# Attention of a two-layer kernel: the next batch's first score group before the turned maxima, and slots of four heads with one key chunk

## What was changed

The first score group of the next batch is issued ahead of the turned maxima, which move from bank 0 to bank 6; the later groups come one slot earlier, and the maxima `mx` get a second buffer. A slot now holds four heads with one chunk of 128 keys in place of two heads with both chunks. The last query chunks are turned in slots 3 and 4 and in bank 7. On ScalarE the normalisation of the last batch but one moves behind the copy of the last batch's sums.

```diff
         texp_i = sb("texp_i", [P, NT], I32)
         slot = sb("slot", [P, C])
         slot_i = sb("slot_i", [P, C], U32)
-        mx = sb("mx", [P, CB, NH])
+        mx = sb("mx", [P, 2, CB, NH])
         MS = sb("MS", [P, CB, 2, SPLIT, NH], F16)
         MT = sb("MT", [P, S], F16)
         rden = sb("rden", [P, CB, NH])
...
-        HEADS_AT = {0: 3, 1: 4, 2: 5, 6: 6, 7: 7}
+        HEADS_AT = {0: 3, 1: 4, 2: 5, 3: 6, 4: 7}
         lgT = XN[0:E0, 0:4, :].rearrange("p c d -> p (c d)")
...
         def head_bank(c):
-            return 6 + c % 2 if c < 3 else (7 if c < 6 else 6)
+            return 6 if c in (0, 2) else 7
         def heads(ap, w):
...
                 act.wait_ge(s_mtr, b + 1)
                 if b:
                     act.wait_ge(s_st, b * HP)
-                nc.scalar.copy(MT[:], ps[:, 0, :].bitcast(F16)[:, 0:S]).then_inc(s_mt, 1)
+                nc.scalar.copy(MT[:], ps[:, 6, :].bitcast(F16)[:, 0:S]).then_inc(s_mt, 1)
             def sums_out(b, g):
...
                         tail(b - 2, 2)
                     if b and r == 3:
                         tail(b - 1, 0)
-                    if b and r == 7:
+                    if r == 7 and 0 < b < B - 1:
                         tail(b - 1, 1)
                     if b == B - 2 and r in (4, 5):
                         split_weights(U0S + r - 4)
                 if b + 1 < B:
                     row_maxima(b + 1)
                 sums_out(b, 1)
+            tail(B - 2, 1)
             tail(B - 2, 2)
             hidden_silu(N0)
             tail(B - 1, 0)
...
                 c2, q = r // (NH // 4), r % (NH // 4)
                 bank = 2 * (r % 2) if b == 0 else 0
                 dve.wait_ge(s_smm, n + 1)
-                nc.vector.tensor_reduce(mx[:, c2, 4 * q:4 * q + 4].rearrange("p (i two) -> p two i", two=2),
+                nc.vector.tensor_reduce(mx[:, b % 2, c2, 4 * q:4 * q + 4].rearrange("p (i two) -> p two i", two=2),
                                         ps[:, bank:bank + 2, :].rearrange("p a (i m) -> p a i m", i=2),
                                         AX.X, ALU.max).then_inc(s_smax, 1)
...
                 dve.wait_ge(s_smax, (b + 1) * SR)
                 for c2 in range(CB):
                     for a in range(2):
-                        ins = nc.vector.tensor_scalar(MS[:, c2, a, 0, :], mx[:, c2, :], -1.0, None, ALU.mult)
+                        ins = nc.vector.tensor_scalar(MS[:, c2, a, 0, :], mx[:, b % 2, c2, :], -1.0, None, ALU.mult)
                 step(ins)
                 for c2 in range(CB):
                     for a in range(2):
-                        ins = nc.vector.scalar_tensor_tensor(MS[:, c2, a, 1, :], mx[:, c2, :], -1.0,
+                        ins = nc.vector.scalar_tensor_tensor(MS[:, c2, a, 1, :], mx[:, b % 2, c2, :], -1.0,
                                                              MS[:, c2, a, 0, :], ALU.mult, ALU.subtract)
                 ins.then_inc(s_ms, 1)
...
             for r in range(SR // 2, SR):
                 score_max(0, r)
             max_operand(0)
+            score_max(1, 0)
             for b in range(B):
                 for r in range(HP):
-                    if b + 1 < B:
-                        score_max(b + 1, r)
+                    if b + 1 < B and r + 1 < SR:
+                        score_max(b + 1, r + 1)
                     if b >= 2 and r == 0:
                         tail(b - 2, 4)
                     if b >= 2 and r == 2:
...
                         attention_out(b, 0)
                 if b + 1 < B:
                     max_operand(b + 1)
+                if b + 2 < B:
+                    score_max(b + 2, 0)
             attention_out(B - 1, 1)
             tail(B - 1, 0)
             tail(B - 1, 1)
...
                 pe.wait_ge(s_qst, c + 1)
                 if c >= 2:
                     pe.wait_ge(s_qtc, c - 1 if c == 3 else c)
-                if c == 6:
-                    pe.wait_ge(s_oev, 1)
                 transposes(ps[:, head_bank(c), :], head_pieces(QS[c % 2]), ident_h, F16).then_inc(s_qtr, 1)
             def scores(b, r):
...
                         pe.wait_ge(s_smax, n - 1)
                 else:
                     pe.wait_ge(s_smax, n)
-                if b and r == 0:
-                    pe.wait_ge(s_mt, b)
                 if q == 0:
                     pe.wait_ge(s_qtc, b * CB + c2 + 1)
                 for h in range(4 * q, 4 * q + 4):
...
             def max_rows(b):
                 pe.wait_ge(s_ms, b + 1)
-                transposes(ps[:, 0, :], [MS[:, c2].rearrange("p a g h -> p (a g h)") for c2 in range(CB)],
+                if b:
+                    pe.wait_ge(s_oev, 2 * b - 1)
+                else:
+                    pe.wait_ge(s_qtc, 3)
+                transposes(ps[:, 6, :], [MS[:, c2].rearrange("p a g h -> p (a g h)") for c2 in range(CB)],
                            ident_h, F16).then_inc(s_mtr, 1)
             def scores_t(b, r):
...
                     pe.wait_ge(s_mt, b + 1)
                 if n >= 2:
                     pe.wait_ge(s_exp, n - 1)
-                for m in range(CB):
-                    for h in (2 * r, 2 * r + 1):
-                        o = ps[:, 2 + 2 * (n % 2) + h % 2, m * S:(m + 1) * S]
-                        nc.tensor.matmul(o, KT[rows(h), h // 2, (b * CB + m) * P:(b * CB + m + 1) * P],
-                                         QT[rows(h), h // 2, b * S:(b + 1) * S], start=True, stop=False)
-                        ins = nc.tensor.matmul(o, selh[rows(h), h, :], MT[rows(h), :], start=False, stop=True)
+                m = r % CB
+                for i in range(4):
+                    h = r // CB * 4 + i
+                    o = ps[:, 2 + 2 * (n % 2) + i % 2, i // 2 * S:(i // 2 + 1) * S]
+                    nc.tensor.matmul(o, KT[rows(h), h // 2, (b * CB + m) * P:(b * CB + m + 1) * P],
+                                     QT[rows(h), h // 2, b * S:(b + 1) * S], start=True, stop=False)
+                    ins = nc.tensor.matmul(o, selh[rows(h), h, :], MT[rows(h), :], start=False, stop=True)
                 ins.then_inc(s_st, 1)
             def values(b, r):
...
                     if b:
                         pe.wait_ge(s_oout, b)
                     else:
-                        pe.wait_ge(s_qtc, 6)
-                for h in (2 * r, 2 * r + 1):
-                    j = 32 * (h % 4)
-                    o = ps[j:j + 32, 6 + h // HP, (h // 4 % 2) * S:(h // 4 % 2 + 1) * S]
-                    for m in range(CB):
-                        ins = nc.tensor.matmul(o, V[:, b * CB + m, h * (DH + 1):h * (DH + 1) + 32],
-                                               PT[n % 2][:, h % 2, m, :], start=(m == 0), stop=(m == CB - 1))
+                        pe.wait_ge(s_qtc, C)
+                m = r % CB
+                for i in range(4):
+                    h = r // CB * 4 + i
+                    o = ps[32 * i:32 * i + 32, 6 + h // HP, (h // 4 % 2) * S:(h // 4 % 2 + 1) * S]
+                    ins = nc.tensor.matmul(o, V[:, b * CB + m, h * (DH + 1):h * (DH + 1) + 32],
+                                           PT[n % 2][:, i % 2, i // 2, :], start=(m == 0), stop=(m == CB - 1))
                 ins.then_inc(s_pv, 1)
             def turn_out(b, g):
...
             queries_turn(2)
             for r in range(SR // 2, SR):
                 scores(0, r)
+            scores(1, 0)
             max_rows(0)
             for b in range(B):
                 for r in range(HP):
                     scores_t(b, r)
-                    if b + 1 < B:
-                        scores(b + 1, r)
+                    if b + 1 < B and r + 1 < SR:
+                        scores(b + 1, r + 1)
                     if b and r == 1:
                         turn_out(b - 1, 1)
                     if r == 5:
...
                         tail(b - 1, r - 3)
                     if r:
                         values(b, r - 1)
+                if b + 2 < B:
+                    scores(b + 2, 0)
                 if b + 1 < B:
                     max_rows(b + 1)
                 values(b, HP - 1)
```

## What the kernel has to compute

```python
def _L1_xattn_ref(x, cond, wq, bq, wkv, bkv, wp, bp):
    NUM_HEADS = 16
    B, N, C = x.shape
    M = cond.shape[1]
    H = NUM_HEADS
    Dh = C // H
    q = _qdq(x) @ _qdq(wq).T + bq
    kv = cond @ wkv.T + bkv
    k, v = jnp.split(kv, 2, axis=-1)
    q = q.reshape(B, N, H, Dh)
    k = k.reshape(B, M, H, Dh)
    v = v.reshape(B, M, H, Dh)
    scale = 1.0 / np.sqrt(Dh)
    attn = jax.nn.softmax(jnp.einsum('bnhd,bmhd->bhnm', q, k) * scale, axis=-1)
    o = jnp.einsum('bhnm,bmhd->bnhd', attn, v).reshape(B, N, C)
    out = _qdq(o) @ _qdq(wp).T + bp
    return out
```

## Where the time went without the edit

| | before |
|---|---|
| median of 3 runs, us | 513.22 (512.92 to 516.47) |
| profiled execution, us | 514.01, span 512.3 |
| granted TensorE clock, mean | 0.922 |
| busy: PE / DVE / ACT / POOL, us | 392.2 / 296.7 / 187.3 / 173.2 |
| maxima, L1391 (x32), us | 38.7 busy, idle before them 19.7 |
| exponentials, L919 (x32), us | 32.8 busy, idle before them 22.9 |
| value matmuls, L1952 (x256), us | 34.5 busy, idle before them 2.4 |
| chain that ended last | PE 51%, DVE 26%, issue 7%, POOL 6%, DMA 5%, ACT 4% |

### Its profile

How to read it: one execution, slowest core, us unless ns; L and a number is a source line. 1 busy time by engine, 2 the same in 40 slices (tenths; PEclk the granted TensorE clock), 3 DMA queues, 4 the chain that set the end, 5 groups by cost and what they waited for, 6 DMA issues and landing times.

```text
span 512.3 us, 7305 instructions
## 1 busy us (share of the span) xinstructions
PE 392.2 (77%) x2252; PEld 267.6 (52%) x2252; DVE 296.7 (58%) x810; ACT 187.3 (37%) x376; POOL 173.2 (34%) x249
## 2 busy tenths in 40 slices
PE   2332699669999999814268978797788999999980
PEld 1221457458888878602134445354666565566660
DVE  3999448735566634798865587754784222222243
ACT  1761575614433332014247545555221111121210
POOL 9432553475555307777037010402032000000032
PEclk9999999969999999965569899999889999999995
DMA  7916820035556933331930400115402011111114
GB/s 232 305 60 198 255 72 2 0 104 165 165 148 156 130 105 92 104 102 46 414 127 1 165 0 2 32 33 183 146 31 83 9 51 44 41 42 41 32 57 129
DMA packets 46758, 52.54 MB, mean 103 GB/s; under 512 B 5017, under 2 KB 41633, under 8 KB 46722
## 3 DMA queue, kind: packets, MB, share of 16 engines
q1 hardware_dynamic: 42162, 39.62, 23.8%
q0 software_dynamic: 4560, 12.46, 10.1%
HBM read 38.83 MB, written 13.24 MB: 102 GB/s over the span
## 4 chain that ended last, share of the span: by engine, by line
PE 51%; DVE 26%; issue 7%; POOL 6%; DMA 5%; ACT 4%; POOLq 0%; DVEq 0%
PE ps L2062 10%; PE ps L1595 9%; PE ps L1801 8%; PE ps L2081 5%; DVE mx L1391 4%; PE ps L1817 4%; PE ps L1952 3%; POOL y L647 2%; PE ps L1610 2%; DVE X L1247 2%; PE ps L1611 2%; PE ps L1612 1%; DVE X L1269 1%; DVE stats L1015 1%; DMA CX<-in_ctx 1%
## 5 line engine op out<-in xcount | busy, mean ns | idle before, releaser
L2062 PE MATMUL ps<-WG,xtT 128*128 x120 | 58.1, 609 | 0.5 <-ACT xtT L955 0.5
L638 POOL DMA_INDIRECT x<-tokens,src_i x47 | 45.2, 962 | 30.7 <-PE ps L1595 26.1
L1801 PE MATMUL ps<-W,x0T 128*128 x188 | 50.2, 391 | 1.7 <-issue 1.7
L1391 DVE TENSOR_REDUCE mx<-ps 128x4 f32<-128x1024 f32 x32 | 38.7, 1221 | 19.7 <-PE ps L1909 19.6
L691 POOL DMA_INDIRECT XN<-expert_out,slot_i x8 | 7.7, 957 | 107.6 <-DMA expert_out<-yt 105.5
L1562 DVE TENSOR_TENSOR ht<-QC,ps 128x512 f32<-128x512 f32 x15 | 10.3, 688 | 54.1 <-ACT QC L964 54.1
L919 ACT ACTIVATE PT<-ps 128x1024 f32<-128x1024 f32 x32 | 32.8, 1027 | 22.9 <-PE ps L1931 22.8
L647 POOL DMA_INDIRECT y<-expert_out,slot_i x32 | 31.2, 976 | 27.4 <-DMA expert_out<-y 18.0
L1801 PEld LDWEIGHTS ps<-W,x0T 128*128 128x128 f32 x188 | 36.5, 196 | 7.0 <-issue 2.1
L1952 PE MATMUL ps<-PT,V 128*32 128x256 f32 x256 | 34.5, 389 | 2.4 <-DVE X L1434 1.2
L1328 DVE COPY h0T<-ps 128x128 f32<-128x128 f32 x47 | 13.7, 292 | 31.1 <-PE ps L1595 28.6
(11 more groups left out here) (313 smaller groups left out, 896.5 us busy)
## 6 DMA issues: line engine op xcount, KB each, us to landing
WG<-in_L_ffn_gate_up_proj SPq DMA_DIRECT2D x8, 1024.0 KB, 8.2
W<-in_L_ffn_we SPq DMA_DIRECT2D x48, 128.0 KB, 3.0
expert_out<-y SPq DMA_DIRECT2D x47, 128.0 KB, 2.2
WD<-in_L_ffn_down_proj SPq DMA_DIRECT2D x8, 512.0 KB, 8.1
dispatched<-QXT SPq DMA_DIRECT2D x1, 1920.0 KB, 8.3
xt<-dispatched SPq DMA_DIRECT2D x15, 128.0 KB, 2.1
expert_out<-yt SPq DMA_DIRECT2D x15, 128.0 KB, 1.7
CX<-in_ctx SPq DMA_DIRECT2D x1, 1024.0 KB, 5.9
```

What stands on the lines that cost most here:

```text
L638: nc.gpsimd.indirect_dma_start(out=x0[i % XBUF][:], out_offset=None, in_=xn_d.ap(), in_offset=bass.IndirectOffsetOnAxis(ap=src0_i[:, i:i + ...
L1391: nc.vector.tensor_reduce(mx[:, c2, 4 * q:4 * q + 4].rearrange("p (i two) -> p two i", two=2), ps[:, bank:bank + 2, :].rearrange("p a (i m ...
L1801: ins = nc.tensor.matmul(ps[:, i % 2, 0:2 * P], x0T[i % 2][:, k, :], W0[:, e, k, :], start=(k == 0), stop=(k == KC - 1))
L2062: ins = nc.tensor.matmul(ps[:, 2 * (i % 2) + half, :], xtT[i % 2][:, k, :], WG[:, e, k, half * I1:(half + 1) * I1], start=(k == 0), stop=( ...
```

## Timing with the edit

Change in run time: -0.77%.

| | before | after |
|---|---|---|
| median, us | 513.5 | 510.05 |
| ratio to before, 95% interval | | 0.9923 (0.9895 to 0.9951) |
| profiled execution, us | 514.01, span 512.3 | 507.15, span 505.4 |
| four attention batches, us | 87.18 | 81.83 |

The medians are those of all 20 executions of each kernel, while the ratio and its interval leave out the slower ones, more than 1.5% above the fastest of the same kernel. The kernel became faster by 0.8%, or 3.9 us (2.5 to 5.4). The forecast was 9.8 us. The profiled executions differ by 6.9 us; 5.35 us of that lie in the four batches. The rest of the program took 425.1 us before and 423.6 us after, and between 422.7 and 425.8 us in the kernels of this study, so that the other 1.5 us are within its scatter.

What follows compares the result with a forecast made beforehand. It took VectorE as nearest to a bound in batches 1 and 2, TensorE busy most of batch 3; 3 + 5 + 2 + 0.3 is 10.3 us, less 0.5 for new waits, 9.8: 503.4 us, 8 in 10 within 499.5 to 508.0.

Steps and rivals of the forecast that it cites:

- The next batch's first score group: Turns of batches: VectorE's wait of about 2.2 us for this group filled three times; about 5 us for batches 1 and 2.
- The lower clock: Batches 1 to 3: TensorE granted the lower clock, 24 slots longer by 0.6 us, 519 us; slower by over 1% 0.04.
- The query chunks: Batch 0, chunks 6 and 7: TensorE's 2.10 us idle for bank 6 goes; with the slow slot, about 3 us.
- the slow slot behind the stall: Batch 0, slot after TensorE's 2.10 us idle, its matmuls below full clock; counted within the query chunks' 3 us.
- Four column groups for the value matmuls: A slot's value matmuls near 0.55 us instead of 1.00; only batch 3, which has no maxima, gains, about 2 us.
- the moved normalisation: End of the last batch: normalisation no longer stands before the copy of its sums, 0.3 us.

## Review

### Why the prediction was wrong

The direction was right and the size was not: 9.8 us were forecast, and the kernel ran at 0.9923 (0.9895 to 0.9951) of the time before, 3.9 us less. The step that failed is one term of the sum. The next batch's first score group, made ahead of the turned maxima, was to give 5 us in batches 1 and 2 of the attention, and gave nothing: together they took 45.01 us before and 45.48 us after. The main cause is that the copy of the turned maxima, which starts the next batch, waits in ScalarE's order behind a normalisation, and that one waits for GpSimd: from the seed of the norm to this copy it took 5.13 us before and 5.14 us after.

- **What held these batches.** In a batch's last slot ScalarE normalises the rows of the batch before. For that it waits for a chain of 14 small operations on GpSimd, which starts from a seed (a first estimate) that VectorE makes. The copy of the turned maxima stood behind it in ScalarE's order. After the change TensorE began to turn the maxima 2.94 us behind the seed in place of 4.23, and they then lay waiting for 1.9 us. The forecast priced VectorE's idle time at the first maximum, some 2.2 us for each batch, and did not follow the turn's own chain of waits, where GpSimd and ScalarE were already last by 0.6 us before the change.
- **That it is this.** With the normalisation moved behind the copy, seed to copy took 3.28 us and batches 1 and 2 took 42.2 us in place of 45.48. With GpSimd's iteration cut from three steps to one (the norm less exact) and nothing moved, seed to copy took 3.27 us in batch 1, the two batches took 43.1 us, and the whole kernel ran at 0.9803 (0.9734 to 0.9872) of the time before.
- **Why the head start did not reach the seed.** VectorE's order puts a batch's tail steps between the maxima. Six maxima stand ahead of the seed in a batch before the change (groups 0 to 5), and six after it (groups 1 to 6). From the copy of the maxima to the seed batch 1 took 17.04 us before and 16.77 after, batch 2 17.72 and 18.43. The group taken ahead shortened mainly the stretch behind the seed, and that was the covered one. In a kernel with two-head slots the earlier group gave 0.00 us in batch 1 and cost 0.99 us in batch 2, and gave 1.36 us in batch 0, where no normalisation stands.
- **The lower clock**, which the forecast named as its rival, came too, and is a second and smaller cause. The granted clock fell from 1.00 to 0.88, 0.86 and 0.85 in batches 1 to 3, that is from the 2.4 GHz level to stretches at 1.2 GHz, which began behind waits of TensorE of 1.05 to 2.20 us; before the change waits of up to 1.48 us stand there at a clock of 1.00. From the copy of the maxima to the seed batch 1 took 16.77 us with such a stretch in it and 16.19 us without, in a kernel that runs the same instructions up to there: a price of 0.58 us. In batch 2 the stretch lies at the start: the first maximum starts 1.90 us behind the copy, and 1.33 us in batch 1 at full clock. The forecast's price, 0.6 us in each of 24 slots and 519 us in all, did not come (24 slots of 0.6 us less the 9.8 us of gains give 517.8 us). With the turned scores made twice the clock was 1.00 in batches 1 and 2 and they took 45.53 us, no gain; but this doubling has a price: in batch 1, with the normalisation moved and the clock at 1.00 both times, it took the batch from 19.47 to 20.34 us. So the doubled kernel shows only that the turns stayed held, with 5.16 us from seed to copy in batch 1. With the normalisation moved as well, the doubling took batches 1 to 3 from 60.80 to 59.45 us. The Trainium skill, TensorE: Matmul & The Clock Gate, The HAM clock gate, says that a block sets the clock by how busy TensorE has been recently. The runs bear this out only in part: batch 1 had TensorE busy 15.89 us of 21.91 at 0.88 and, with the scores doubled, 17.52 us of 22.22 at 1.00; but with the normalisation moved it was busy 13.60 us of 19.47 at 1.00, so the busy time of a whole batch does not tell its clock.
- **The query chunks** in slots 3 and 4 were priced at 3 us with the slow slot behind the stall. Batch 0 gave 4.06 us in all. Of this 2.18 us came from these chunks (measured alone, in the kernel before), 1.36 us from the earlier score group and 0.52 us from the four-head slots. So the term was too big for the chunks, and batch 0 came out above it by the luck of two gains that the forecast had not put there.
- **Four column groups for the value matmuls** held: 0.55 us were forecast for a slot, 0.57 us measured, where it was 1.00. Batch 3 gave 1.76 us of the forecast 2.3 (values and the normalisation behind the last sums together), at a clock of 0.85; with two-head slots put back it was 1.62 us longer, so the moved normalisation gave 0.1 to 0.2 us of its 0.3. The Trainium skill, TensorEngine Tiling (Array Packing), Key Properties, says that tiles of the array work independently, loading weights and multiplying in parallel; the trace agrees, with 0.57 us for four matmuls in four column groups against 1.00 us in two.
- **What the profile does not hold.** The four batches gave 5.35 us in the profiled executions, the whole span 6.9 us, and the times only 3.9. The changed kernel's executions with a mean clock of 0.866 to 0.907 took 508.44 to 516.12 us, those at 0.917 and more 504.66 to 508.26, and the profiled one is of these. So the last 3 us went with the lower clock; in which stage is not shown.

How far the forecast could have come is seen in batch 1. With the normalisation moved and the clock at 1.00 it took 19.47 us against 22.17 before, a gain of 2.70 us where about 2.5 were forecast. Batch 2 took 21.98 us against 22.84 with the normalisation moved and the clock at 1.00, a gain of 0.86 us: 1.9 us came at its end, and 1.0 us was lost at its start, where a step of VectorE needs the normalised rows and started 3.59 us behind the copy in place of 2.59 (with GpSimd's iteration cut and the order left as it was, 2.66). The turned scores were doubled in that kernel; what batch 2 would take at a clock of 1.00 without the doubling stays open.

### What to carry to other kernels

Before a wait is priced as gain, follow the engine that ends the stage in order: what else stands in the in-order queue of each engine that the result passes through, and when that is ready. Work moved ahead shortens a stage only if it shortens the chain that ends last. Here a chain of 5.1 us from a seed on VectorE through GpSimd and ScalarE ended last, and the same number of maxima stood ahead of that seed as before, so the chain ended about where it had ended. The turned maxima had waited 0.6 us for that chain already; when they came 1.3 us sooner, they waited 1.9 us. And work that is added to hold the clock up has a price of its own, which is to be measured where the clock is the same with and without it.

### What the runs showed of the hardware

Four fp32 value matmuls (128 rows, 32 columns, 256 moving columns, two records each) took 1.00 us in two column groups and 0.57 us in four. Making the same 8 matmuls of the turned scores a second time in each slot of batches 1 and 2 brought their granted clock from 0.88 and 0.86 back to 1.00. With the normalisation moved, it made batch 1 longer by 0.87 us, at a clock of 1.00 with and without it, but batches 1 to 3 together took 59.45 us with the added work and 60.80 us without. In batch 3 a stretch with the same 21 matmuls took 2.18 us at a clock of 1.00 and 3.24 us at 0.61. A small operation of GpSimd on 128x2 elements took 0.19 to 0.22 us, and the next one in the chain started 0.27 to 0.30 us after it had started.
